# Three rotating PSUM banks for scores and output turns, and values in runs of two quarters

**Profiler page.** One profiled execution on the slowest core, in us unless ns is written; L12 is line 12 of the kernel. 1 busy time (PEld: TensorE's weight loads), 2 busy tenths in 40 slices (PEclk: granted clock), 3 DMA queues, 4 the chain that ended last, 5 costly groups with the idle time before them and its releaser, 6 DMA issues. The chain is left out here.

```text
span 1063.3 us, 21493 instructions
## 1 busy us (share of the span) xinstructions
PE 977.7 (92%) x7727; PEld 563.2 (53%) x7728; DVE 608.6 (57%) x1728; ACT 480.9 (45%) x656; POOL 571.3 (54%) x566
## 2 busy tenths in 40 slices
PE   6948999999996998958999999999999999999996
PEld 3614444444564453633444444448655677777654
DVE  3987777777745123896777777757442222222135
ACT  2317777777753211415777777763210122232210
POOL 2458888888951900347999989863017200000074
PEclk9969999999998998986999999999699999999998
DMA  8374544435102160253232323202542211221134
GB/s 283 132 224 86 173 93 145 122 120 161 31 22 79 40 207 1 90 178 110 61 108 57 105 51 99 65 2 82 209 132 105 75 60 59 64 64 59 45 102 136
DMA packets 90388, 107.35 MB, mean 101 GB/s; under 512 B 12848, under 2 KB 72632, under 8 KB 90296
## 3 DMA queue, kind: packets, MB, share of 16 engines
q1 hardware_dynamic: 82448, 88.54, 27.8%
q0 software_dynamic: 4416, 13.64, 3.9%
q10 hardware_dynamic: 3432, 3.94, 1.3%
HBM read 76.84 MB, written 29.23 MB: 100 GB/s over the span
## 5 line engine op out<-in xcount | busy, mean ns | idle before, releaser
L538 ACT ACTIVATE pT<-ps 128x1024 f32<-128x1024 f32 x256 | 248.4, 1023 | 112.6 <-PE ps L414 112.4
L401 PE MATMUL ps<-ks,qs 97*128 97x512 bf16 (+1 forms) x512 | 180.7, 401 | 37.6 <-DVEq L467 27.1
L576 POOL TENSOR_TENSOR s<-nmax,s 128x512 f32<-128x512 f32 x192 | 196.9, 1042 | 29.9 <-DVE nmax L481 23.3
L576 POOL TENSOR_TENSOR xT<-nmax,xT 128x512 f32<-128x512 f32 x192 | 197.0, 1042 | 23.7 <-DVE nmax L481 22.6
L481 DVE CUSTOM_DVE_ANT_0 s<-ps,bias 128x512 f32<-128x512 f32 x256 | 166.7, 689 | 55.6 <-PE ps L401 54.0
L481 DVE CUSTOM_DVE_ANT_0 xT<-ps,bias 128x512 f32<-128x512 f32 x256 | 166.7, 689 | 48.8 <-PE ps L401 46.6
L401 PEld LDWEIGHTS ps<-ks,qs 97*128 97x128 bf16 (+1 forms) x512 | 45.6, 96 | 190.9 <-DVE nmax L481 126.9
L429 PE MATMUL ps<-pT,vq 128*32 128x512 f32 x1024 | 135.1, 604 | 2.3
L1054 POOL DMA_INDIRECT tok<-slots_out,slot x16 | 15.6, 976 | 180.7 <-DMA slots_out<-y 176.1
L1121 PE MATMUL ps<-gu,xgT 128*128 x312 | 98.8, 460 | 0.7 <-ACT xgT L1204 0.7
L1072 PE MATMUL ps<-xT,sgu 128*128 128x512 f32 (+1 forms) x192 | 86.9, 609 | 2.2 <-DVE h L1325 1.4
(11 more groups left out here) (157 smaller groups left out, 1243.7 us busy)
## 6 DMA issues: line engine op xcount, KB each, us to landing
bias<-in_bias SPq DMA_DIRECT2D x16, 1024.0 KB, 7.5
qk_scratch<-parts SPq DMA_DIRECT2D x32, 384.0 KB, 2.5
qs<-qk_scratch SPq DMA_DIRECT2D x180, 64.0 KB, 2.8
ks<-qk_scratch SPq DMA_DIRECT2D x180, 64.0 KB, 2.9
gu<-in_gate_up SPq DMA_DIRECT2D x8, 704.0 KB, 9.7
slots_in<-zeros POOLq DMA_DIRECT2D x4, 1280.0 KB, 6.2
xg<-slots_in SPq DMA_DIRECT2D x39, 128.0 KB, 2.0
slots_out<-y SPq DMA_DIRECT2D x39, 128.0 KB, 1.7
```

The lines of the kernel that those rows point to most:

```text
L401: nc.tensor.matmul(sb.ps[:, qt % 2, :], at.qs[0:K, b % 2, j, qt * P:(qt + 1) * P], at.ks[0:K, b % 2, j, :], start=True, stop=True).then_in ...
L538: nc.scalar.activation(at.pT[:, slot(m // HG, m % HG), 2 * half:2 * half + 2, :], sb.ps[:, 2 + 2 * half:4 + 2 * half, :], ACT.Exp).then_in ...
L576: nc.gpsimd.tensor_tensor(s, at.nmax[:, m % 4, qt:qt + 1].to_broadcast([P, S]), s, ALU.subtract).then_inc(pool_less_max, 1)
```

**Timings so far.**

| | before |
|---|---|
| median of three runs | 1064.54 us |
| the profiled execution, its own time | 1065.04 us |
| span of its trace | 1063.3 us |
| TensorE busy (matmul) | 977.7 us, 92% |
| VectorE busy | 608.6 us, 57% |
| GpSimd busy | 571.3 us, 54% |
| ScalarE busy | 480.9 us, 45% |
| first and last score tile of the program issued at | 71.8 and 705.9 us |
| 72 to 305 us (attention of layer 0): TensorE, GpSimd busy | 226.25, 201.93 of 233 us |
| 470 to 715 us (the last projections and attention of layer 1): TensorE, GpSimd busy | 230.12, 209.10 of 245 us |
| mean granted TensorE clock | 0.957 of full speed |

**Reference program.**

```python
# layer 0 (layer 1: the same with a mask in place of relative_bias)
q, k, v = split_heads(xn @ Wq + bq), split_heads(ctx @ Wk + bk), split_heads(ctx @ Wv + bv)
scores = einsum('bhqd,bhkd->bhqk', q, k) / sqrt(16) + relative_bias   # 4 x 16 x 512 x 512
attn = softmax(where(key_mask, scores, -inf))
x = x + tanh(g) * (einsum('bhqk,bhkd->bhqd', attn, v) merged over heads @ Wo + bo)
```

**Modification.** A list of all uses of the score banks in their order is built ahead of the program: every score tile, and each output turn after the second score tile of its step. The use at place i gets bank 0, 1 or 7, in turn, and waits until the use three places before it was read. Bank 7 no longer belongs to the output turn alone. And TensorE no longer does one quarter of the values in every step, but two in every odd step (j = 1 and j = 3) and none in the even ones.

```diff
--- before.py
+++ after.py
@@ -365,6 +365,20 @@
 
         return (hg, b - 1) if b else (hg - 1, B - 1)
 
+    ring = []
+    for u in range(GROUPS * M * QT):
+        ring.append((biased, u + 1 + 2))
+        g, at_tile = divmod(u - 9, 16)
+        if at_tile == 0 and g >= 2:
+            ring.append((out_done, g - 2 + 1 + 1))
+    ring += [(out_done, GROUPS * B - 1 + 1), (out_done, GROUPS * B + 1)]
+    tile_place = [i for i, (read, _) in enumerate(ring) if read is biased]
+    out_place = [i for i, (read, _) in enumerate(ring) if read is out_done]
+
+    def ring_bank(place):
+
+        return (0, 1, 7)[place % 3]
+
     def slot(b, j):
 
         return j + HG * (b % 2) if j < HG - 1 else j
@@ -397,8 +411,10 @@
                 for qt in qts:
                     if j == 0 and qt == 0:
                         pe.wait_ge(qk_loaded[b % 2], (hg * 2 + (m // HG) // 2 + 1) * (16 * LOADS))
-                    pe.wait_ge(biased, hg * 64 + 4 * m + qt + 1)
-                    nc.tensor.matmul(sb.ps[:, qt % 2, :], at.qs[0:K, b % 2, j, qt * P:(qt + 1) * P],
+                    place = tile_place[hg * 64 + 4 * m + qt]
+                    if place >= 3:
+                        pe.wait_ge(*ring[place - 3])
+                    nc.tensor.matmul(sb.ps[:, ring_bank(place), :], at.qs[0:K, b % 2, j, qt * P:(qt + 1) * P],
                                      at.ks[0:K, b % 2, j, :], start=True, stop=True).then_inc(scores_done, 1)
 
             def turn(hg, m):
@@ -433,9 +449,10 @@
 
             def turn_out(hg, b):
                 pe.wait_ge(out_kept, hg * B + b + 2)
-                pe.wait_ge(out_done, hg * B + b + 1)
+                place = out_place[hg * B + b]
+                pe.wait_ge(*ring[place - 3])
                 for qt in range(QT):
-                    last = nc.tensor.transpose(sb.ps[:, 7, qt * P:(qt + 1) * P], at.oT[:, qt * P:(qt + 1) * P],
+                    last = nc.tensor.transpose(sb.ps[:, ring_bank(place), qt * P:(qt + 1) * P], at.oT[:, qt * P:(qt + 1) * P],
                                                sb.ident[:, :])
                 last.then_inc(out_turned, 1)
 
@@ -446,8 +463,9 @@
                 for m in range(M):
                     b, j = m // HG, m % HG
                     ahead = not (last and m + 2 >= M)
-                    if not (first and b == 0):
-                        values(*before(hg, b), j)
+                    if j % 2 == 1 and not (first and b == 0):
+                        for kt in (j - 1, j):
+                            values(*before(hg, b), kt)
                     if ahead:
                         scores(hg, m + 2, (0, 1))
                     if j == 0 and not (first and b < 2):
@@ -479,23 +497,24 @@
                         dve.wait_ge(turned, (hg * M + m) * 2 + 2)
                     dve.sem_inc(granted, 1)
                     nc.vector.tensor_tensor_reduce(
-                        at.s[m % 4][:, qt, :], sb.ps[:, qt % 2, :], at.bias[:, j if per_head_bias else 0, qt, :],
+                        at.s[m % 4][:, qt, :], sb.ps[:, ring_bank(tile_place[u - 1 + hg * 64]), :], at.bias[:, j if per_head_bias else 0, qt, :],
                         -1.0, 3.0e38, ALU.add, ALU.min, at.nmax[:, m % 4, qt:qt + 1]).then_inc(biased, 1)
 
-            def turned_out():
-
-                return sb.ps[:, 7, :].rearrange("p (t j w) -> p t j w", t=QT, j=HG)
+            def turned_out(hg, b):
+
+                return sb.ps[:, ring_bank(out_place[hg * B + b]), :].rearrange("p (t j w) -> p t j w", t=QT, j=HG)
 
             def invert_sums(hg, b):
                 dve.wait_ge(out_turned, hg * B + b + 2)
-                nc.vector.reciprocal(at.rsum[:, :, :], turned_out()[:, :, :, DH]).then_inc(sums_ready, 1)
+                dve.wait_ge(out_done, hg * B + b + 1)
+                nc.vector.reciprocal(at.rsum[:, :, :], turned_out(hg, b)[:, :, :, DH]).then_inc(sums_ready, 1)
 
             def normalise(hg, b):
                 dve.wait_ge(sums_ready, hg * B + b + 1)
                 dst = sb.tok[:, b * QT:(b + 1) * QT, :].rearrange("p t (g f) -> p g t f", g=GROUPS)
                 nc.vector.tensor_tensor(
                     dst[:, bass.ds(hg, 1), :, :].rearrange("p g t (j d) -> p (g t) j d", j=HG),
-                    turned_out()[:, :, :, 0:DH], at.rsum[:, :, :].unsqueeze(3).to_broadcast([P, QT, HG, DH]),
+                    turned_out(hg, b)[:, :, :, 0:DH], at.rsum[:, :, :].unsqueeze(3).to_broadcast([P, QT, HG, DH]),
                     ALU.mult).then_inc(out_done, 1)
 
             add_bias(0, 0, range(QT))
```

**Effect.** The kernel now needs 1.2% more time.

The changed kernel took 1075.98 us (median of 9 runs, 1072.37 to 1080.86), the kernel before 1064.53 us beside it (10 runs, 1061.22 to 1066.8): the recorded ratio of the runs is 1.0116, with a 95% interval of 1.0095 to 1.0137 (the quotient of the two medians is 1.0108). The change made the kernel slower, by 11.45 us from median to median.

What follows compares the result with a forecast made beforehand. TensorE's fixed issue order was taken to bound the attention stages; +0.1 and +0.44 us per four steps, about +0.5, over 28 groups gave +15 us. It predicted 1078 us, range 1056 to 1092.

Steps and rivals of the forecast that it cites:

- TensorE's program order sets the pace: Attention stages: TensorE issues score tiles, turns and value matmuls in fixed order, 3.42 us a step; no other engine holds it long.
- the two-bank wait: Second score tile before the turn waits for VectorE's bank, about 0.2 us a step; the third bank removes 0.4 a pair.
- Four tiles in a row meet three banks: Even steps: without values between, the fourth tile waits until about 1.33 us after the first, costing 0.65 to 0.7 a pair.
- The forecast pair of 6.89 us: Two attention steps after the change, summed from turns, tiles and values: 6.89 us against 6.84, nothing gained.
- The output turn comes fifth in the ring: Output turn's step: it needs the second tile's bank, free about 2.0 us after the first issue; adds 0.88 us, not 0.44.
- what is saved in fill: Value matmuls: joining two value quarters saves one fill, about 0.13 us.
- The sum: Two layers' loops: +0.1 and +0.44, about +0.5 us per four steps, over 28 groups +15 us, all on the path.
- That nothing outside the loops changes: Rest of the kernel: unstated assumption; the forecast's +15 us came only from the 28 groups in the two layers' loops.
- The strongest way to the other side: Attention loops: fourth tile's wait mostly covered, pair about 6.25 us, kernel about 1042 us; chance of faster 0.17.

**Why the prediction was right, and which terms were off.**

The kernel got slower because joining the values (the value matmuls of two steps done in every other one) takes them out of the even steps, where they stood between score tiles; four tiles in a row then wait for VectorE to leave a bank. Four steps of the loop show it for all four combinations, each number from the trace of a kernel that was run, with the median of its runs:

| | two score banks, output in its own | ring of three banks |
|---|---|---|
| one quarter of the values each step | 14.10 us (the kernel before, 1064.53 us) | 13.46 us (1043.09 us) |
| two quarters every other step | 15.43 us (1105.55 us) | 14.72 us (the changed kernel, 1075.98 us) |

With the values put back to a quarter a step, and the ring kept, the kernel took 1043.09 us, 2.4% less than the kernel before (1066.33 us beside it and beside the 1105.55 us). The ring gives 0.64 us per four steps and the pairing takes 1.26. The third bank is a gain in both rows; it softens what the pairing does, and does not undo it.

- *TensorE's program order sets the pace, and the two-bank wait costs 0.2 us a step.* Right. With only the banks changed, and the wait gone, a step went from 3.42 to 3.23 us, which is the sum of TensorE's own pieces (turn 1.15, two tiles 0.54, values 1.00, two tiles 0.54).
- *Four tiles in a row meet three banks, and the fourth waits for VectorE until 1.33 us after the first.* Right: 1.34 us in the trace, of which VectorE's start takes 0.58, its pass with the maximum 0.70 and the hand-over 0.06. The forecast pair of 6.89 us is the measured 6.89. The Trainium skill ("Perfetto Trace Analysis", Optimizing Tensor Performance, Matmuls) advises rotating independent matmul groups through different PSUM banks so that evacuation overlaps the next group. The traces agree for tiles with other work between them, where no tile waited on three banks; with four tiles in a row on three banks the evacuation was exposed for about 0.68 us a pair (three tiles take 0.82 us and one 0.39, so they follow 0.22 us apart and the fourth would have gone at 0.66 instead of 1.34).
- *The output turn comes fifth in the ring, waits for the second tile's bank, and adds 0.88 us instead of 0.44.* Right, a little small: it adds 0.94. Issued behind the heads' turn it added 0.47 us, four steps fell from 14.72 to 14.25 us, and in runs of like mean clock the kernel was 11.4 to 13.5 us faster than the changed one. So of the 1.26 us that the pairing takes per four steps about 0.5 is the place of the output turn ahead of the turn. The other 0.8 is by subtraction the fourth tile's wait less what is saved in fill: a pair of steps takes 6.89 us, against 2 x 3.23 = 6.46 with the values spread. No kernel was run with the four tiles in a row and without the wait. The Trainium skill ("PSUM — Partial Sum Buffer", Engine vs sequencer instructions) says that matmuls start and complete in program order; the trace agrees, since the turn of the heads, which shares no bank with the ring, started only at 254.47 us, behind the output turn that had waited until 253.91.
- *The sum: +0.54 us for each of 28 groups of four steps, 15 us.* The term per group was 0.62 us, and there were 26 full stretches, together +15.55 us. The ends of the two loops gave another 2.64 us, so the loops cost 18.2 us. Added to the 1064.5 us of the kernel before, the sum gives 1079.5 us; why 1078 was named the forecast does not say.
- *That nothing outside the loops changes.* This was taken for granted and did not hold, and it is why the measured time lies below the forecast although the loops cost more than the sum. From the first score tile to the first output division of layer 1 the changed kernel took 34.10 us and the kernel before 39.35. On three banks the first ten tiles were through in 5.77 us instead of 7.40, and the changed kernel spent some 9 us at half clock there and the kernel before some 19. With 1.8 us of small differences ahead of the two attentions and in the start of the first this brings 18.2 us down to the 11.1 us of the spans. So 1075.98 us lies as near to 1078 as it does in part by luck: a miss of 3 us in the loops and one of 7 us outside them have opposite signs.
- *The strongest way to the other side, about 1042 us if the bank waits vanish.* It did not happen in the changed kernel: VectorE started 0.58 us after the first tile, and the fourth waited 0.51 us in nearly every pair. That the ring without the pairing took 1043.09 us is near this number by coincidence: its steps have no wait because the values stand between the tiles, and it saves no fill.

**What to carry to other kernels.**

When a producer's tiles pass through a ring of banks, count how many it issues in a row between two pieces of other work. A tile beyond the number of banks waits until the tile that had its bank before has been read (here the fourth on three banks, and the third on two, started 1.34 us or more after the first), and the work behind it in the engine's program waited too. Work that needs no bank of the ring is better spread between such tiles than joined: joining these values cost 0.43 us a pair of steps (6.89 against 6.46), though it saved some fill. A use of the ring that nobody waits for soon, like the output turn here, did better behind a long independent piece (it added 0.47 us) than ahead of it (0.94).

**What the runs showed that was not expected.**

The loops are so regular that 14.10, 13.46, 15.43, 14.72 and 14.25 us repeat within some 0.1 us for nearly all their stretches. The starts are not. From the first score tile to the first turn, from there on to the first output division, and of both at half clock, the five traces have (us, layer 0 and layer 1):

| kernel | ten tiles | from there to the division | at half clock |
|---|---|---|---|
| before | 7.34, 7.40 | 29.71, 31.95 | 9.9, 19.3 |
| two banks, values joined | 7.34, 7.41 | 36.73, 31.75 | 31.1, 15.0 |
| the changed kernel | 5.74, 5.77 | 31.63, 28.33 | 15.3, 8.8 |
| ring, a quarter of the values each step | 5.73, 5.76 | 33.37, 27.88 | 24.1, 9.0 |
| ring, values joined, output turn behind the turn | 5.73, 5.77 | 31.90, 28.79 | 12.2, 8.8 |

The ten tiles gain 1.6 us by the third bank in every trace: with no turn and no values between them, two banks made TensorE wait for VectorE at every pair of tiles. That is 3.2 us in the two layers. What follows varies with the clock and, on three banks in layer 0, with a wait for the load of the keys' mask (2.90, 1.97 and 3.66 us in the order of the table). In the last kernel the division also comes 1.4 us later in its step. In layer 1 the three kernels with the ring were at full clock sooner than the two without; with one trace for each kernel and no such order in layer 0 it stays open whether that comes from the ring or from where the clock's fall and rise happened to lie.

The runs' times say the same. At the same mean clock (0.951 to 0.953) the kernel before took 1064.6 to 1066.9 us and the changed kernel 1079.0 and 1080.9 us, on average some 14 us more and not the 18.2 that the loops and their ends cost. The 3.2 us of the ten tiles are most of what lies between.
